# Two pairs of narrow value groups placed back to back, and a transposition written as a plain matmul, in a transformer block on one core

## What was changed

The values of the third step of each half (256 wide, `HELD`) are held back by one slot and issued directly ahead of those of the fourth step (128 wide). Ahead of the first feed-forward products behind the last unit, the same holds: both groups come behind those products. The transposition of the maxima becomes a matmul of the parts on the identity with a float32 result, and its wait on a register count loses the `nop` that stood behind it.

```diff
+HELD = (STEPS_C0 - 2, NSTEP - 2)
...
                 elif kind == "mt":
-                    loop_wait(pe, mp_cut[a], unit + 1)
-                    last = nc.tensor.transpose(out[0:PARTS * MT, 0:P // 2].bitcast(BF16),
-                                               mpart[:, a].rearrange("p c h t -> p (c h t)"), ident_b[:])
+                    pe.wait_ge(mp_cut[a], unit + 1)
+                    last = nc.tensor.matmul(out[0:PARTS * MT, 0:P], mpart[:, a].rearrange("p c h t -> p (c h t)"),
+                                            ident_b[:], start=True, stop=True)
...
-                    was_here = t - 1 < NSTEP - AHEAD
-                    values(step - 1, (s - 1) % NSTEP, par if was_here else 1 - par, unit if was_here else unit + 1)
+                    for back in (2, 1):
+                        done = (s - back) % NSTEP
+                        if (done in HELD) == (back == 2):
+                            was_here = t - back < NSTEP - AHEAD
+                            values(step - back, done, par if was_here else 1 - par, unit if was_here else unit + 1)
                 if last:
...
                     up(NC * NH, 0, 0)
-                    values(UNITS * NSTEP - 1, NSTEP - 1, par, unit)
+                    for s in (NSTEP - 2, NSTEP - 1):
+                        values(UNITS * NSTEP - NSTEP + s, s, par, unit)
                     ring_item(("ot", 1, 0, 0), 1, ring0 + pos, unit, par, unit)
...
-                    nc.vector.tensor_copy(mt[:, a, :], src[0:PARTS * MT, 0:P // 2].bitcast(BF16)).then_inc(ring_free, 1)
+                    nc.vector.tensor_copy(mt[:, a, :], src[0:PARTS * MT, 0:P]).then_inc(ring_free, 1)
```

## The computation

```python
def _L0_attn_ref(x, Wqkv, bqkv, Wo, bo):
    kqv = x @ Wqkv + bqkv
    kqv = kqv.reshape(b, s, 3, NUM_HEADS, HEAD_SIZE)
    q = kqv[:, :, 0]
    k = kqv[:, :, 1]
    v = kqv[:, :, 2]
    scores = jnp.einsum('bsnh,btnh->bnst', k, q) / math.sqrt(HEAD_SIZE)
    ones = jnp.ones_like(scores)
    scores = jnp.triu(scores) + -10000.0 * jnp.tril(ones, k=-1)
    attn = jax.nn.softmax(scores, axis=2)
    out = jnp.einsum('bnkq,bknh->bqnh', attn, v)
    out = out.reshape(b, s, NUM_HEADS * HEAD_SIZE)
    return out @ Wo + bo
...
x = x + 0.5 * _L0_ffn_ref(_layernorm(x, axis=-1), L0_ffn_W1, L0_ffn_W2, L0_ffn_W3)
x = x + _L0_attn_ref(_layernorm(x, axis=-1), L0_attn_Wqkv, L0_attn_bqkv, L0_attn_Wo, L0_attn_bo)
x = x + 0.5 * _L0_ffn_ref(_layernorm(x, axis=-1), L0_ffn_W1, L0_ffn_W2, L0_ffn_W3)
```

## Baseline

| | before |
|---|---|
| time, median of 3 runs | 631.73 us (630.92 to 632.75) |
| profiled execution: its own time / span | 632.52 us / 630.7 us |
| TensorE matmul busy | 591.8 us (94%) |
| VectorE busy | 409.9 us (65%) |
| ScalarE busy | 290.7 us (46%) |
| GpSimd busy | 152.7 us (24%) |
| mean granted TensorE clock | 0.990 |
| chain that ended last | TensorE 87%, VectorE 6%, ScalarE 2% |
| value groups (L688), TensorE busy | 82.9 us, 96 groups |
| attention units, a typical one | about 30.4 us |

### Profiler output for the unedited kernel

One profiled execution on the slowest core, in us unless ns is written; L12 is line 12 of the kernel. 1 busy time (PEld: TensorE's weight loads), 2 busy tenths in 40 slices (PEclk: granted clock), 3 DMA queues, 4 the chain that ended last, 5 costly groups with the idle time before them and its releaser, 6 DMA issues.

```text
span 630.7 us, 11593 instructions
## 1 busy us (share of the span) xinstructions
PE 591.8 (94%) x3862; PEld 403.1 (64%) x3862; DVE 409.9 (65%) x794; ACT 290.7 (46%) x437; POOL 152.7 (24%) x232
## 2 busy tenths in 40 slices
PE   0798999999989979999999999999999999999996
PEld 0587888888877643443444444344447989898885
DVE  6686554536368876878887888888843543645433
ACT  1433233323353465666666666656574242333221
POOL 4219000000053663242423233332331100100000
PEclk9998999999989999999999999999999999999999
DMA  9300000000048433113021212110000001000001
GB/s 310 128 2 1 1 1 0 0 0 0 1 126 222 109 96 77 55 49 78 26 76 28 73 45 57 51 52 1 3 0 2 1 1 34 1 33 0 33 2 34
DMA packets 25936, 28.49 MB, mean 45 GB/s; under 512 B 4144, under 2 KB 22576, under 8 KB 25904
## 3 DMA queue, kind: packets, MB, share of 16 engines
q1 hardware_dynamic: 25904, 28.08, 15.5%
HBM read 19.48 MB, written 8.39 MB: 44 GB/s over the span
## 4 chain that ended last, share of the span: by engine, by line
PE 87%; DVE 6%; ACT 2%; issue 2%; DMA 1%; POOL 1%; SPq 0%; DVEq 0%; ACTq 0%; POOLq 0%
PE bank L501 28%; PE pair L516 14%; PE bank L688 12%; PE pair L673 10%; PE bank L646 10%; PE pair L601 2%; PE bank L652 2%; PE pair L460 2%; DVE mp L1192 2%; DVE xn L1024 1%; PE pair L488 1%; PE bank L661 1%; DMA w_raw<-in_w2t 1%; ACT probs L950 1%; PE bank L629 1%
## 5 line engine op out<-in xcount | busy, mean ns | idle before, releaser
L1192 DVE TENSOR_REDUCE mp<-bank 128x1 f32<-128x512 f32 (+3 forms) x304 | 182.0, 655 | 39.7 <-PE bank L652 23.8
L501 PE MATMUL bank<-xt,w 128*128 (+1 forms) x768 | 190.8, 398 | 2.5 <-DVE xt L1032 2.5
L950 ACT ACTIVATE probs<-pair 128x1024 f32<-128x1024 f32 (+1 forms) x192 | 150.0, 812 | 72.0 <-PE pair L673 70.9
L501 PEld LDWEIGHTS bank<-xt,w 128*128 128x128 f32 x768 | 142.3, 191 | 31.0 <-DVE xt L1032 2.9
L516 PE MATMUL pair<-w,uh 128*128 128x256 f32 x512 | 103.5, 285 | 3.1 <-DVE ul L1093 1.7
L646 PE MATMUL bank<-ks,qs 96*128 96x512 bf16 (+3 forms) x384 | 99.0, 327 | 1.6 <-DMA ks<-parts 1.0
L1088 DVE TENSOR_TENSOR u<-u,bank 128x512 f32<-128x512 f32 x64 | 43.8, 684 | 82.9 <-PE bank L501 82.0
L673 PE MATMUL pair<-qs,ks 99*128 99x512 bf16 (+3 forms) x384 | 93.9, 329 | 1.4 <-ACT probs L950 1.3
L516 PEld LDWEIGHTS pair<-w,uh 128*128 128x128 f32 x512 | 84.6, 192 | 6.6 <-DVE w L1098 2.2
L850 ACT CAST uh<-u 128x512 fp32r<-128x512 f32 x64 | 39.6, 619 | 106.0 <-DVE u L1088 103.8
L688 PE MATMUL bank<-probs,vg 128*32 128x512 f32 (+3 forms) x768 | 82.9, 504 | 2.2 <-ACT probs L950 2.0
(11 more groups left out here) (117 smaller groups left out, 506.1 us busy)
## 6 DMA issues: line engine op xcount, KB each, us to landing
parts<-stage SPq DMA_DIRECT2D x32, 192.0 KB, 2.7
qs<-parts SPq DMA_DIRECT2D x16, 192.0 KB, 2.9
qs<-parts SPq DMA_DIRECT2D x48, 64.0 KB, 2.6
ks<-parts SPq DMA_DIRECT2D x16, 192.0 KB, 2.9
ks<-parts SPq DMA_DIRECT2D x48, 64.0 KB, 2.5
x<-in_x SPq DMA_DIRECT2D x4, 512.0 KB, 9.4
out_tokens<-x SPq DMA_DIRECT2D x4, 512.0 KB, 3.0
w_raw<-in_w2t SPq DMA_DIRECT2D x1, 1024.0 KB, 6.2
```

Source lines behind the costliest of these rows:

```text
L501: last = nc.tensor.matmul(ps[hc % 2][:], w[:, wp, d, hc * P:(hc + 1) * P], xt[:, bass.ds(c, 1), xp, d, :].rearrange("p o t -> p (o t)"), s ...
L950: nc.scalar.activation(probs[:, s % RING, 2 * p:2 * p + 2, 0:CH - q0], ps_s[p][:, :, 0:CH - q0], ACT.Exp, scale=SCALE).then_inc(p_done, 1)
L1192: nc.vector.reduce_max(mp[:, at:at + heads], src[:, 0:heads * n].rearrange("p (h n) -> p h n", n=n), AX.X).then_inc(ring_free, 1)
```

## Measured

Change in run time: +0.56%.

| | before | after |
|---|---|---|
| time, median of 7 runs each | 630.92 us | 634.50 us |
| ratio of times, 95% interval | | 1.0056 (1.0043 to 1.0068) |
| profiled execution: its own time / span | 632.52 / 630.7 us | 634.05 / 632.2 us |
| one unit, mean of the five between 270 and 422 us | 30.37 us | 30.88 us |

The change made the kernel slower by 3.6 us. The two profiled spans differ by less, 1.5 us, because the one of before belongs to an execution 1.6 us above the median. The units settle it: the transposition of slot 2 comes at 270.09 and 421.96 in the trace of before, and at 269.19 and 423.59 in that of after, five units further on in each, so a unit takes 0.51 us longer. The body has seven such units (the eighth has no products for a next unit), and seven times 0.51 us are 3.6 us.

The account below looks back on a forecast made before the run. TensorE bounds the attention, but VectorE's reductions pace the touched slots through the three-bank ring. First half +0.1, second half 0, plain matmul -0.2: -0.1 us a unit, -0.8 us over 8 units, giving 631.0 us, between 628.6 and 633.4 us.

Parts of the forecast that it names:

- What a pair saves: Value groups issued back to back on TensorE: about 0.15 us fixed cost saved once per pair, 16 pairs, 2.4 us at most.
- The first half: TensorE waits 0.2 to 0.4 us for a bank, then the pair leaves VectorE without work: +0.1 us net a unit.
- The second half: Eight reductions in 4.95 us, then the cut; the pair's saving ends in the wait ahead of the transposition: 0.
- the wait for the cut of the maxima: Second half, at the transposition: the cut's last part ends 0.10 us ahead of it, and the pair's saving ends there: 0.
- The plain matmul without the `nop`: At the transposition in each half, 0.15 us issue time ahead of one: saves some 0.1 us each, -0.2 us a unit.
- The strongest way to the slower side: Bank wait, starved VectorE, late output copy: 0.4 us in both halves; 636.5 us worst, 633.5 us if half; slower chance 0.21.
- the loss of 6.4 us: Slower side, both halves: 16 times 0.4 us, less the matmul's 1.6 us; 633.5 us if half comes true.
- The faster case: The whole 2.4 us of the pairs and 0.2 us for each transposition arrive: 626.5 us; chance of over 0.3% faster 0.30.

## Review

### Why the prediction was wrong

The prediction was 631.0 us, 0.1 us a unit less than before, in a range of 628.6 to 633.4 us. Measured were 634.5 us for 630.9 us, 0.51 us a unit more, ratio 1.0056 (1.0043 to 1.0068). A unit is one batch and group of four heads; its second half has the eight steps that end with the widths 256 and 128. TensorE hands its products for the next unit to VectorE through a ring of three PSUM banks, and VectorE reduces them to maxima.

The main cause is that each half holds a stretch in which VectorE reduces bank after bank, and the 256-wide value group in its middle was free time for it. With the group moved four items (ring products) on, behind the end of the slot, TensorE comes to these items early and waits for banks of the ring: in the second half 0.35 us ahead of one item and 0.20 us ahead of another, 0.55 us a unit, against 0.23 us that the pair saves. When each reduction read half of its columns, so that in the body of the attention no wait for a bank was seen, the same pair made the second half 0.33 us shorter (17.07 to 16.74 us), where with whole reductions it made it 0.34 us longer (17.52 to 17.86 us).

Step by step:

- **What a pair saves** was predicted as 0.15 us, from two groups of 0.57 and 0.36 us whose widths differ by 128 columns. The pair took 0.79 us, 0.14 us less, and the entry into a value group, 0.09 us, is also paid only once: 0.23 us. The step was right, and its size too small by a third. The page "TensorEngine Tiling (Array Packing)" of the Trainium skill, section Key Properties, says that changing the tiling mode drains TensorE. These rows are in line with it, since value groups use 32 columns each and their neighbours the whole array, and a pair has one such way in and one out; no run here separates a drain from another fixed cost of a group.
- **The first half** was predicted to lose 0.1 us a unit, by a wait of 0.2 to 0.4 us for a bank. With the plain matmul and the first pair alone a unit was 0.16 us longer than with the plain matmul alone, and the kernel took 632.1 us. The size held, but the first to hold TensorE was something that the prediction did not name: the scores of slot 4 are the first to use rows of maxima that a DMA writes, and their start fell from 3.41 us behind the transposition (the 256-wide group in between covered the load) to 3.08 us, which is when the load had landed; TensorE waited 0.34 us. The ring stood right behind: with scores of that step that leave out these rows, the kernel took 632.06 us for 632.08 us, and TensorE waited 0.30 us for a bank instead.
- **The second half** was predicted to gain and lose nothing. This is the step that failed, and it is the largest term: 0.33 us a unit. With the plain matmul and this pair alone the kernel took 632.6 us, and a unit 30.74 us for 30.41 us without the pair. The row of eight reductions in 4.95 us without a pause was read as a chain that TensorE merely joins at its end, at the transposition. But the ring lets TensorE run only three items ahead, so every item within such a chain is a place where TensorE can be stopped, and without the group between them two of them stopped it.
- **Why the loss is not taken up at the transposition.** The prediction held that what the second pair changes ends in the wait for the cut of the maxima, the four short VectorE instructions that split them into three parts. That would need a cut whose end stays where it was. The traces show one that moves along: the copy of the output by ScalarE waits 0.64 us for the pair, where before it waited for nothing; the exponentials behind it are late, and so is the mask on GpSimd, by 0.33 us; and one cast of the cut ends only with that mask (0.62 us beside it, 0.17 us without). From the end of the pair to the transposition it takes 3.37 us with or without the pair. That the mask carries the delay through is read from the times and was not tried by itself; that the whole 0.33 us has arisen by the end of the pair (3.92 us before it from the start of slot 11, 4.25 us now) is measured. The page "GPSIMD Engine Reference" of the Trainium skill, section Specifications, says that GpSimd shares its SBUF interfaces with VectorE and that there is contention with VectorE's instructions in a 2-port mode or with two SBUF inputs. The two durations of the cast are in line with this; that the cast is one of these forms is not shown by a run.
- **The plain matmul without the `nop`** was predicted to save 0.2 us a unit. This step failed too, and by nearly as much as the second half. With it alone the kernel took 630.8 us beside 630.9 us, and a unit 30.41 us for 30.37. The next matmul starts 0.17 us behind that of slot 7 in both forms. The 0.15 us of issue time ahead of the transposition of slot 2 was a wait for the cut of the maxima and not a cost of the `nop`: without it the same matmul shows 0.20 us of waiting for the cut.
- **The strongest way to the slower side** was set as a wait for a bank and a starved VectorE in both halves, with a late copy of the output, 633.5 to 636.5 us, with a chance of 0.21 for anything slower by over 0.3%. The measured time lies in it, and this comes nearest to what happened, but not in every part: the halves lost 0.16 and 0.33 us and not 0.4 us each, the first was held by a DMA first, and the late copy, which is there in the second half, delayed the mask and the cut and not the next values.

The terms measured, 0.04, 0.16 and 0.33 us, sum to 0.53 us a unit, for 0.51 us measured with all of them; over seven units that is 3.6 to 3.7 us. The kernel's times alone fall short of that: 1.2 us for the first pair and 1.8 us for the second make 3.0 us, for 3.6 us with both.

Three sums of the prediction are off by a little. It started from the 631.73 us of the first three runs, where seven gave 630.92 us, and 0.8 us less than 631.73 is 630.9 us. Half of the loss of 6.4 us, less the 1.6 us of the matmul, gives 633.3 and not 633.5 us. The faster case, 2.4 us and 16 times 0.2 us less, gives 626.1 and not 626.5 us. All three are small beside the 3.5 us by which the forecast missed.

### What to carry to other kernels

Work of the busiest engine that another engine doesn't have to follow up (here value products without a reduction) is the pause in which that other engine catches up; before it is moved for a fixed cost of 0.2 us, find how far ahead the ring between the two lets the first one run, at each item up to the new place. List also every wait that the moved work had covered, loads included, since it was the first to show here. And a row of one engine without idle time, next to a ring of few buffers, means that the other is close to waiting at each item, not only where the row ends.

### What the runs showed of the hardware that was not expected

- A 128x16 cast on VectorE took 0.17 us by itself and 0.49 to 0.63 us when GpSimd's 0.64 us mask was running, with its end at the end of the mask. It need not be the cast: in the last unit of the kernel before, the two-input subtraction of the same size met the mask (451.24 to 451.87) and took 0.62 us (451.28 to 451.90). A cast that began at 233.34, beside a GpSimd memset from 233.18 to 234.98, took 1.67 us.
- A transposition of 48 columns and the same as a plain matmul on the identity take the same place on TensorE, 0.17 us to the next matmul. The copy of the result by VectorE took 0.22 us from float32 and 0.15 us from bfloat16.
- The 12 KB of maxima rows reached the scores 2.34 us after VectorE's copy had ended (331.72 to 334.06 after the change), and 2.34 us with halved reductions and both pairs too (327.21 to 329.55).
